# Gate and leak of a scan as one recurrence, its high weights loaded once, GpSimd's wide operations held behind h

**Profile.** How to read it: one execution, slowest core, us unless ns; L and a number is a source line. 1 busy time by engine, 2 the same in 40 slices (tenths; PEclk the granted TensorE clock), 3 DMA queues, 4 the chain that set the end, 5 groups by cost and what they waited for, 6 DMA issues and landing times.

```text
span 1269.4 us, 81517 instructions
## 1 busy us (share of the span) xinstructions
PE 1217.5 (96%) x33812; PEld 1165.7 (92%) x33812; DVE 1135.6 (89%) x6833; ACT 702.2 (55%) x3780; POOL 382.7 (30%) x1300
## 2 busy tenths in 40 slices
PE   4899999999999999999999999999999999999984
PEld 4689999999999999999999999999999999999873
DVE  6889999999999999999999999999999999999863
ACT  4555555555555555555555555555555555555543
POOL 3112333333223333223333323233332233332222
PEclk8999999999999999999999999999999999999855
DMA  9000000000000000000000000000000000000000
GB/s 301 7 8 11 12 9 11 12 13 12 11 12 9 11 13 12 13 11 8 13 10 13 12 11 13 9 12 10 13 13 11 13 9 12 6 9 9 6 7 8
DMA packets 34627, 22.62 MB, mean 18 GB/s; under 512 B 19280, under 2 KB 33232, under 8 KB 34256
## 3 DMA queue, kind: packets, MB, share of 16 engines
q1 hardware_dynamic: 33024, 17.31, 4.7%
q10 hardware_dynamic: 1232, 0.10, 0.1%
HBM read 13.20 MB, written 4.19 MB: 14 GB/s over the span
## 4 chain that ended last, share of the span: by engine, by line
PE 91%; DVE 5%; issue 2%; ACT 1%; POOL 1%; DMA 1%; ACTq 0%; POOLq 0%; DVEq 0%
PE fo_ps L787 20%; PE up_ps L787 20%; PE ig_ps L787 20%; PE tok_ps L787 17%; PE scan_ps L787 14%; DVE gate_sums L714 1%; DVE moe_sum L611 1%; DMA router_bias<-router_b_dram 1%; PE tok_ps L868 0%; DVE gated L741 0%; DVE s_pre L748 0%; DVE parts L731 0%; ACT cell_gates L472 0%; DVE h_both L756 0%; DVE hid_lo L636 0%
## 5 line engine op out<-in xcount | busy, mean ns | idle before, releaser
L416 POOL TENSOR_TENSOR s_lo<-s_hist,s_hi 128x16 f16<-128x16 f32 x511 | 128.8, 252 | 791.8 <-ACT s_hist L489 791.7
L472 ACT ACTIVATE cell_gates<-gate_sums 128x48 f32<-128x48 f32 x512 | 125.1, 244 | 307.0 <-DVE gate_sums L714 306.9
L787 PE MATMUL fo_ps<-h_both,Wh_lo 128*128 128x8 f16 x4096 | 251.6, 167 | 15.1 <-DVE h_both L756 12.7
L787 PE MATMUL fo_ps<-h_both,Wh_hi 128*128 128x16 f16 x4096 | 250.5, 169 | 0.0
L714 DVE TENSOR_REDUCE gate_sums<-fo_ps 128x16 f32<-128x32 f32 x1024 | 190.4, 186 | 56.7 <-PE fo_ps L787 49.3
L787 PEld LDWEIGHTS fo_ps<-h_both,Wh_lo 128*128 128x128 f16 x4096 | 192.1, 96 | 44.7 <-DVE h_both L756 19.5
L787 PE MATMUL up_ps<-x_hi,W1e_hi 128*128 128x128 f16 x1024 | 194.2, 220 | 2.1 <-DVE hid_hi L625 1.7
L787 PE MATMUL up_ps<-x_hi,W1e_lo 128*128 128x128 f16 x1024 | 193.9, 220 | 0.0
L787 PE MATMUL up_ps<-x_lo,W1e_hi 128*128 128x128 f16 x1024 | 193.9, 220 | 0.0
L481 ACT ACTIVATE cell_gates<-gate_sums 128x16 f32<-128x16 f32 x512 | 111.3, 217 | 148.5 <-DVE gate_sums L714 148.5
L787 PE MATMUL ig_ps<-h_both,Wh_hi 128*128 128x16 f16 x4096 | 176.5, 169 | 0.0
(11 more groups left out here) (164 smaller groups left out, 4613.7 us busy)
## 6 DMA issues: line engine op xcount, KB each, us to landing
x_in<-x_dram SPq DMA_DIRECT2D x32, 128.0 KB, 2.5
out_dram<-y SPq DMA_DIRECT2D x64, 64.0 KB, 1.9
W1e_sb<-W1e_dram SPq DMA_DIRECT2D x4, 512.0 KB, 9.0
W2e_sb<-W2e_dram SPq DMA_DIRECT2D x4, 512.0 KB, 8.8
w_sb<-w_dram SPq DMA_DIRECT2D x3, 512.0 KB, 8.4
Wx_sb<-Wx_dram SPq DMA_DIRECT2D x1, 1024.0 KB, 10.0
Wh_sb<-Wh_dram SPq DMA_DIRECT2D x1, 1024.0 KB, 11.1
gateW<-L_W_dram SPq DMA_DIRECT2D x2, 256.0 KB, 3.3
```

Source lines behind the costliest of these rows:

```text
L416: pool.tensor_tensor(s_lo[:, (scan + 1) % 2], was, s_hi[:, (scan + 1) % 2], ALU.subtract)\
L472: act.activation(now[:, 0:3 * HB], gate_sums[:, s % 2, 0:3 * HB], ACT.Tanh, scale=0.5 / SCALE)\
L787: return mm(to, w, a, start=start, stop=True, skip_group_check=True)
```

**Old kernel.**

| | us |
|---|---|
| median of 3 runs | 1269.81 (1268.19 to 1270.61) |
| the profiled execution, its own time | 1271.16 |
| its span in the trace | 1269.4 |
| TensorE matmuls busy | 1217.5 (96%) |
| VectorE busy | 1135.6 (89%) |
| ScalarE busy | 702.2 (55%) |
| GpSimd busy | 382.7 (30%) |

**Computes.**

```python
# x (8, 512, 256); four layers, each added to x: a wavelet (x1), a mixture of experts (x2), an LSTM, a leaky scan
def step(carry, xw_t):                      # L2: LSTM, h0 = cond
    A = xw_t + prev_h @ Wh
    i, f, o, g = sigmoid(A_i), sigmoid(A_f), sigmoid(A_o), tanh(A_g)
    next_c = f * prev_c + i * g
    next_h = o * jnp.tanh(next_c)
...
leak = 1.0 - alpha                          # L3: z = x after the LSTM was added
def step(h, z_t):
    gate = jax.nn.sigmoid(h @ Wh.T + z_t @ Wz.T + b)
    h_new = jnp.tanh(h * leak + gate * z_t)
```

**Patch.** Scan: the state's high and low part are put side by side (`s_both`), the high weights run once over both into two halves of `scan_ps`, and VectorE adds the halves (`s_sums`) before ScalarE's tanh. The gate's product and the leak are one `tensor_tensor_scan` over pairs: the first element of a pair is z (factor 0), the second multiplies it by the gate's tanh and adds z + leaked, which GpSimd now prepares (`add_leaked`; `leak` is doubled and the tanh behind has scale 0.5). It stands on VectorE between h and h's low part. z is made in one operation on VectorE, and ScalarE copies its high part. GpSimd's wide operations (low parts of x1, x2 and z, and the sum y) wait until the low part of the step's h is out (`behind_h`). TensorE runs one piece of filler between i, g and o, and the scan's high weights after o; ScalarE runs gelu and the scan's tanh at the start of the next step.

```diff
# GpSimd
+            def behind_h(s):
+                if 0 <= s < T - 1:
+                    pool.wait_ge(lo_ready, s + 2)
+
+            def add_leaked(scan):
+                add = s_add[:, scan // PART % 2, scan % PART].rearrange("p b k n -> p k b n")
+                pool.wait_ge(z_ready, scan // PART + 1)
+                pool.wait_ge(leaked_ready, scan + 1)
+                pool.tensor_tensor(add[:, :, :, 1], add[:, :, :, 0], leaked[:, :, :], ALU.add).then_inc(add_ready, 1)
...
                     if v == X1_SPLIT_AT and c > 0:
                         pool.wait_ge(x1_high, c + 1)
+                        behind_h(s)
                         pool.tensor_tensor(x1_p[1][:, c % 2], x1T[:, c % 3], x1_p[0][:, c % 2], ALU.subtract)\
                             .then_inc(x1_low, 1)
...
# ScalarE
+                p = part_at(s, Z_AFTER)
+                if p is not None:
+                    wait(act, scan_in_done, p)
+                    act.wait_ge(z_ready, p + 1)
+                    act.activation(z_p[0][:, :, :], z_of[p % 2], ACT.Copy).then_inc(z_high, 1)
...
                 if 0 <= scan < T:
-                    act.wait_ge(s_pre_done, scan + 1)
-                    if scan < T - 1:
-                        act.activation(s_hi[:, (scan + 1) % 2], s_pre[:, :, :], ACT.Tanh).then_inc(s_hi_ready, 1)
-                    act.activation(s_hist[:, scan // PART % 2, :, scan % PART, :], s_pre[:, :, :], ACT.Tanh)\
-                       .then_inc(s_hist_ready, 1)
+                    act.wait_ge(s_summed, scan + 1)
+                    act.activation(s_turn[:, :, :, 1].rearrange("p b k -> p k b"),
+                                   s_sums[:, :].rearrange("p (k b) -> p k b", b=B), ACT.Tanh, scale=0.5 / SCALE).then_inc(s_sig, 1)
...
# VectorE
                 if 0 <= scan < T:
-                    dve.wait_ge(s_sig, scan + 1)
-                    dve.scalar_tensor_tensor(out=gated[:, :, :], in0=s_gate[:, :, :], scalar=1.0,
-                                             in1=z[:, scan // PART % 2, :, scan % PART, :], op0=ALU.add,
-                                             op1=ALU.mult).then_inc(s_gated, 1)
+                    s_at = scan % PART * B
+                    dve.wait_ge(s_done, scan + 1)
+                    dve.tensor_reduce(s_sums[:, :].rearrange("p (o b) -> p o b", b=B),
+                                      scan_ps[:, :, :, s_at:s_at + B].rearrange("p a o b -> p o b a"), AX.X, ALU.add)\
+                       .then_inc(s_summed, 1)
                 route_step(s)
-                if 0 <= scan < T:
-                    dve.wait_ge(s_gated, scan + 1)
-                    dve.wait_ge(leaked_ready, scan + 1)
-                    dve.scalar_tensor_tensor(out=s_pre[:, :, :], in0=gated[:, :, :], scalar=0.5,
-                                             in1=leaked[:, :, :], op0=ALU.mult, op1=ALU.add).then_inc(s_pre_done, 1)
...
                     dve.scalar_tensor_tensor(out=h_now, in0=o, scalar=1.0, in1=tc, op0=ALU.add, op1=ALU.mult)\
                        .then_inc(h2_ready, 1)
+                if 0 <= scan < T:
+                    dve.wait_ge(s_sig, scan + 1)
+                    dve.wait_ge(add_ready, scan + 1)
+                    dve.tensor_tensor_scan(out=s_links[:, :, :, :].rearrange("p b k n -> p (b k n)"),
+                                           data0=s_turn[:, :, :, :].rearrange("p b k n -> p (b k n)"),
+                                           data1=s_add[:, scan // PART % 2, scan % PART].rearrange("p b k n -> p (b k n)"),
+                                           initial=0.0, op0=ALU.mult, op1=ALU.add).then_inc(s_pre_done, 1)
...
# TensorE
                     pe.wait_ge(s_hi_ready, scan + 1)
                     for o in range(KD):
                         for k in range(KD):
-                            for w in leak_p:
-                                add(scan_ps[:, o, s_at:s_at + B], w[:, k, P * o:P * (o + 1)], s_hi[:, scan % 2, k, :])
-                    pe.wait_ge(s_lo_ready, scan + 1)
-                    for o in range(KD):
-                        for k in range(KD):
-                            ins = add(scan_ps[:, o, s_at:s_at + B], leak_p[0][:, k, P * o:P * (o + 1)],
-                                      s_lo[:, scan % 2, k, :])
-                    ins.then_inc(s_done, 1)
+                            add(scan_ps[:, 0, o, s_at:s_at + B], leak_p[1][:, k, P * o:P * (o + 1)],
+                                s_both[:, scan % 2, k, 0, :])
+                pieces = fill_pieces(s)
                 if 0 <= s < T:
+                    fill(pieces[:1])
+                    pieces = pieces[1:]
                     pe.wait_ge(f_summed, s + 1)
...
                     ins.then_inc(o_done, 1)
-                fill(s)
+                if 0 <= scan < T:
+                    pe.wait_ge(s_lo_ready, scan + 1)
+                    for o in range(KD):
+                        for k in range(KD):
+                            ins = add(scan_ps[:, :, o, s_at:s_at + B], leak_p[0][:, k, P * o:P * (o + 1)],
+                                      s_both[:, scan % 2, k])
+                    ins.then_inc(s_done, 1)
+                fill(pieces)
```

More of the change, by code:

```diff
@@ L208, in build @@
         h2 = sb("h2", [P, 2, KD, PART, B])
-        z = sb("z", [P, 2, KD, PART, B])
-        s_gate = sb("s_gate", [P, KD, B])
-        gated = sb("gated", [P, KD, B])
+        s_add = sb("s_add", [P, 2, PART, B, KD, 2])
+        s_turn = sb("s_turn", [P, B, KD, 2])
+        s_links = sb("s_links", [P, B, KD, 2])
+        z_of = [s_add[:, r, :, :, :, 0].rearrange("p t b k -> p k (t b)") for r in range(2)]
+        s_pre = s_links[:, :, :, 1].rearrange("p b k -> p k b")
         leaked = sb("leaked", [P, KD, B])
-        s_pre = sb("s_pre", [P, KD, B])
-        s_hi = sb("s_hi", [P, 2, KD, B], F16)
-        s_lo = sb("s_lo", [P, 2, KD, B], F16)
+        s_both = sb("s_both", [P, 2, KD, 2, B], F16)
+        s_sums = sb("s_sums", [P, KD * B])
         s_hist = sb("s_hist", [P, 2, KD, PART, B])
@@ L225, in build @@
         tok_ps = pb("tok_ps", [P, 512])
-        scan_ps = pb("scan_ps", [P, KD, PTOK])
+        scan_ps = pb("scan_ps", [P, 2, KD, PTOK])
         w_cond, w_gate, w_vecs, w_bias = sem("w_cond"), sem("w_gate"), sem("w_vecs"), sem("w_bias")
@@ L256, in build @@
         hi_ready, h2_ready, lo_ready = sem("hi_ready"), sem("h2_ready"), sem("lo_ready")
-        z_ready, z_split, scan_in_done = sem("z_ready"), sem("z_split"), sem("scan_in_done")
-        s_done, s_sig, s_gated, s_pre_done = sem("s_done"), sem("s_sig"), sem("s_gated"), sem("s_pre_done")
-        s_hi_ready, s_lo_ready, leaked_ready = sem("s_hi_ready"), sem("s_lo_ready"), sem("leaked_ready")
+        z_ready, z_high, z_split, scan_in_done = sem("z_ready"), sem("z_high"), sem("z_split"), sem("scan_in_done")
+        s_done, s_summed, s_sig, s_pre_done = sem("s_done"), sem("s_summed"), sem("s_sig"), sem("s_pre_done")
+        s_hi_ready, s_lo_ready = sem("s_hi_ready"), sem("s_lo_ready")
+        leaked_ready, add_ready = sem("leaked_ready"), sem("add_ready")
         s_hist_ready = sem("s_hist_ready")
@@ L348, in _ @@
             pool.memset(cell_gates[:, 0, 3 * HB:4 * HB], 0.0).then_inc(consts, 1)
+            pool.memset(s_turn[:, :, :, :], 0.0).then_inc(consts, 1)
             pool.wait_ge(chain, CH_STATE)
@@ L354, in _ @@
                 .then_inc(lo_ready, 1)
-            pool.tensor_tensor(s_lo[:, 0], condT[:, :, :], s_hi[:, 0], ALU.subtract).then_inc(s_lo_ready, 1)
+            pool.tensor_tensor(s_both[:, 0, :, 1, :], condT[:, :, :], s_both[:, 0, :, 0, :], ALU.subtract).then_inc(s_lo_ready, 1)
             pool.tensor_tensor(leaked[:, :, :], condT[:, :, :], leak[:, :, :], ALU.mult).then_inc(leaked_ready, 1)
@@ L396, in _ @@
                 if p is not None:
-                    pool.wait_ge(z_ready, p + 1)
-                    pool.tensor_tensor(z_p[1][:, :, :], z[:, p % 2].rearrange("p k t b -> p k (t b)"),
-                                       z_p[0][:, :, :], ALU.subtract).then_inc(z_split, 1)
+                    pool.wait_ge(z_high, p + 1)
+                    behind_h(s)
+                    pool.tensor_tensor(z_p[1][:, :, :], z_of[p % 2], z_p[0][:, :, :], ALU.subtract).then_inc(z_split, 1)
                 p = part_at(s, Y_AFTER)
@@ L403, in _ @@
                     pool.wait_ge(s_hist_ready, PART * (p + 1))
[L404 to L407, removed]
+                    behind_h(s)
+                    pool.tensor_tensor(y[:, p % 2].rearrange("p k t b -> p k (t b)"), z_of[p % 2],
+                                       s_hist[:, p % 2].rearrange("p k t b -> p k (t b)"), ALU.add).then_inc(y_ready, 1)
                 for c, v in live(s):
@@ L412, in _ @@
                             .then_inc(exp_ready, 1)
+                if scan == -1:
+                    add_leaked(0)
                 if 0 <= scan < T - 1:
@@ L415, in _ @@
                     pool.wait_ge(s_hist_ready, scan + 1)
```

(80 more changed lines are left out.)

**Outcome.** The kernel now needs 5.0% more time.

The changed kernel takes 1332.74 us (1330.59 to 1336.61), the kernel before beside it 1269.0 us: ratio 1.0504, 95% interval 1.0488 to 1.0521. It is 64 us slower and outside the predicted range, whose upper end lay 37 us above the kernel before.

The account below looks back on a forecast made before the run. The prediction took steps to be bound by TensorE's work, with the LSTM's recurrence close below. Fewer matmuls -28, VectorE's recurrence +5 and the router's wait +35 gave +12 us: 1281 us, range 1252 to 1307.

Parts of the forecast that it names:

- The wait itself: At the router's matmuls TensorE stands until GpSimd's held low part of x1 is out: 1.2 us in 29 chunks, 35 us lost.
- The clock: TensorE's granted clock behind the router's wait: the prediction gave it no cost, charging only the wait's 1.2 us a chunk.
- The gain from four matmuls fewer: TensorE's scan: four matmuls fewer a step, about 0.09 us, 48 us over 512 steps; half to two thirds taken, 28 us.
- The prediction's floor: LSTM recurrence: no step under 2.24 us, against an average of 2.33 us, so at most 0.09 us a step to gain.
- The prediction's case for a faster kernel: Most steps bound by TensorE, not the recurrence: whole 48 us come off, about 1255 us despite router waits; chance of faster 0.27.
- VectorE's recurrence ahead of h's low part: On VectorE, the recurrence of gate and leak delays h's low part: 0.01 us a step allowed, 5 us lost.

**Why the prediction was wrong: the wait was seen, what the wait does to the clock was not, and the gain was too large.**

**The main cause.** Nearly all of the loss of 64 us comes from one hold: GpSimd makes the low part of x1 only when the step's low h is out. The router's matmuls at the end of the same step need that part, and TensorE works in order, so it stands 1.3 us in each of 29 chunks and the next LSTM step starts late. With this hold alone taken out of the changed kernel, it took 1283.8 us instead of 1332.7, and 1272.0 us when the operation was also cut short, so that it held up VectorE far less; with this hold alone put into the kernel before, that took 1346.8 us instead of about 1269.

**The wait itself: right.** The prediction had 1.2 us in 29 chunks, 35 us. The step with the wait takes 3.54 us instead of 2.26 even at full clock, 1.28 us, times 29 is 37 us; the list of waits shows 42.2 us, of which 4.6 us is the wait of the prologue.

**The clock: missed altogether; this is the step that failed.** The prediction charged the wait with its own length and put what the clock does behind it at nothing. In one such place TensorE was busy for 1.24 of 2.60 us, and then the granted clock was 0.50 (1.2 GHz) for 6.8 us, so the two steps behind the wait got longer as well: 2.62 and 2.95 us on average, against 2.33 and 2.45 us with the clock kept up. With 40 useless matmuls put into the wait, the mean granted clock rose from 0.924 to 0.966 and the time fell from 1332.7 to 1308.7 us: 24 us are the clock's. Without them the time is within 2 us of the upper end of the predicted range, 1307 us.

**The gain from four matmuls fewer: 28 us expected, 5 us kept in the steps.** The prediction's floor, the LSTM's own chain from one h to the next of about 2.25 us, fits the traces: four steps of each chunk of 16, away from the wait, went from 2.30 to 2.26 us, and none of the 16 went under 2.25 on average. The twelve steps of a chunk away from the wait give 0.41 us a chunk, about 13 us in 32 chunks. But the prediction put no price on most of what was moved. With the clock kept up, the step in which x1's low part is made and the two behind the wait took 0.27 us a chunk more than before, some 8 us: ahead of the first of these the traces show TensorE wait 0.15 us for the sum that VectorE now makes late in the step, before it may overwrite the scan's accumulators; for the other two the first filler piece ahead of the LSTM's o gate (a tile of its gates, which needs the held low part of x2) is the likely reason, read from the order in the trace and not tried alone. Some 6 us more lie ahead of the first h and behind the last filled step; their cause stays open. The wait's 37 us, the clock's 24 and these 6, less the 5, come to 62 of the 64 us. With x1's low part unheld and cut short the changed kernel took 1272.0 us against 1269.7: nothing is left of the gain. The prediction's case for a faster kernel was also summed wrongly: 48 us off and its own 5 and 35 on give 1262 us from 1269.8, not 1255.

**VectorE's recurrence ahead of h's low part: small, as expected.** The scan operation took 0.22 us, but the next operation began 0.14 us after its start, and the low part of h began 0.32 us after the high part where it was 0.30 us before. That is 0.02 us a step, at most 10 us; how much of it the kernel paid is not shown, and the 5 us allowed for it are of that order.

**What the holds gain, on which the prediction put no number.** In the changed kernel GpSimd has one more operation in each step and gets its input later, so its wide operations begin 1.2 us into the step instead of 0.6 us. Unheld, they run beside the LSTM's own short operations on VectorE, which stand until the GpSimd operation ends: the LSTM's products took 0.60 us instead of 0.19, starting 0.11 us behind the start of x1's low part and ending 0.05 us behind its end. With none held the kernel took 1309.2 us, with only x1 unheld 1283.8, and with x1's operation cut to a quarter 1272.0. So holding those of x2, z and y is worth 25 us here, and holding x1's saves a collision of 12 us at the price of a wait and a clock of about 61 us. In the kernel before, the same operation of 0.67 us lay beside VectorE operations that read PSUM, which took their usual 0.41 us, and the products took at most 0.19 us in every step.

The Trainium skill, "SBUF — State Buffer", section "Who interferes with whom", says that a VectorE instruction with two inputs in SBUF contends with a GpSimd instruction that reads SBUF, and that one with at most one input in SBUF, outside certain fast modes, does not. The traces agree on both: 0.60 instead of 0.19 us for the products (two SBUF inputs), 0.41 us either way for the expert layer's products (one input in PSUM).

**What to carry to other kernels.**

Before an operation is held back to keep it from colliding, look up who waits for its result and where that stands in the consumer's program order: an in-order engine turns the hold into a stop for everything behind it. Price a new idle stretch of TensorE by more than its length, since the granted clock can fall behind it (here 24 us beside the waits' own 37); useless matmuls in the gap show how much of a loss is the clock. When GpSimd work moves within a step, ask which VectorE operations it comes to lie beside, and whether those read SBUF twice or read PSUM.

**What the runs showed of the hardware that was not expected.**

- With waits of about 1.3 us, once in about 39 us, on a TensorE that is busy otherwise, the mean granted clock was 0.924 instead of 0.968; with 40 small matmuls in each wait it was 0.966.
- A GpSimd operation of 128x256 elements (0.67 us) held a VectorE operation of 128x32 elements (else 0.19 us) to its own end, 0.60 us; one of 128x64 (0.31 us) did so too, and VectorE's took at most 0.25 us. In all 56 of these meetings VectorE's operation ended 0.04 to 0.05 us behind GpSimd's.
- A VectorE scan over 32 elements took 0.22 us, and an independent operation behind it could start 0.14 us after its start.
